# Values ahead of the projection of O in every pair of an attention and expert kernel

## The chip, the cores and the metric

The kernel runs on 1 core of a Trainium2 chip. The metric is the device time of one execution in microseconds. Before the change it was 297.25 us, the median of 3 runs (296.59 to 297.3).

## The reference

Inputs are x and a context, both (8, 512, 256) in float32, so 4096 tokens of 256 channels. First a gated cross-attention, then a gated layer of 8 experts with one expert per token:

```
x = x + tanh(g_xattn[0]) * xattn(layernorm(x), ctx)
x = x + tanh(g_ffn[0])   * ffn(layernorm(x))

xattn:  Q = (x @ Wq.T).reshape(b, l, 16, 16).swapaxes(-2, -1)      # K, V of the context alike
        qk = einsum('blih,bljh->blij', Q, K) / 4
        valued = einsum('blij,bljh->blih', softmax(qk, -1), V)
        return valued.swapaxes(-2, -1).reshape(b, l, 256) @ Wo.T
ffn:    idx = argmax(softmax(x @ Wg + bg))
        out = W2[idx] applied to gelu(x @ W1[idx] + b1[idx]), + b2[idx]
```

The attention is of each token by itself: for every token a 16 x 16 matrix of the 16 channels of a head against each other, summed over the 16 heads.

## The kernel before, in words

The 4096 tokens are 32 tiles of 128, taken as 16 pairs of tiles. Each engine has its own program, a list of slots, one for each pair k; an engine's slot works on several pairs at different stages, and semaphores tie the engines together. `slots` (L260) writes the first ones out, runs a hardware loop over the middle ones (for TensorE slots 2 to 13, two slots in each turn of the loop; for VectorE slots 6 to 13, four in each turn) and hands the last two pairs, 14 and 15, to a function `end()` written out by hand. The order of the calls in a slot is the order of execution on that engine.

TensorE's slot k (L498):

- `scores(k)` (L430): 64 matmuls into the bank `so`, each with weights of 128 rows and 32 columns (token blocks of Q) and a moving operand of 128 columns of K, which SyncE has spread by DMA into a block-diagonal tile `kb`.
- `project_kv(k + 2, q, 0)` (L394): K and V of the first tile of a later pair, 2 matmuls of 512 columns into `pr` (the trace shows each float32 matmul as two instructions, so 4 there).
- `transpose_o(k - 1)` (L464), the turned, divided values of the preceding pair, into `to`.
- `project_q(k + 1)` (L417), with the gate's columns, 264 columns into `qo`.
- `transpose_a(k)` (L443), the exponentials turned into `tr`.
- in odd slots `ranks(batch)` (L487): small bf16 matmuls that count, for a batch of two pairs, the rank of each token in its expert, into the bank `av`.
- `project_kv(k + 2, q, 1)`: the second tile.
- `project_o(k - 1)` (L476): the projection of O of the preceding pair, 264 columns, into `qo`. It waits for the copy of the turned values (`ot_out`) and for ScalarE to have read Q out of `qo` (`qn_done`).
- `values(k)` (L450): 64 matmuls into `av`, each again with weights 32 columns wide (the attention) and V's block-diagonal tile `vb` moving. It waits for ScalarE's copy of the attention (`at_out`, L670), for the turn of the preceding values out of `av` (`om_done`), in odd slots for the ranks to have been read out of `av` (`rank_read`), and for the DMAs of `vb`.

ScalarE's slot k: exponentials of k, copy of the turned O of k - 1 (L675), Q of k + 1 scaled out of `qo` (L656), copy of the attention of k (L670).

VectorE's slot k (L1065): turn the values of k - 1 out of `av` (`turn_o`, L858); the statistics of the rows of k - 2 (`stats_1`, `stats_2`, L872, L878); `largest(k)` and `shift(k)` of the scores (L828, L833); sums, their inverse and its turn; in odd slots the seven steps that pick the expert (`pick_1` to `pick_7`, L890 to L922, the last writes the one-hot rows `oh_b` that `ranks` reads); `turn_q(k + 1)` (L819), which the next scores need; in odd slots `read_ranks` and `place_1` (L924, L929); statistics of x; turn K and V of k + 2 out of `pr` (L798, L804); last `residual(k - 1)` (L863), which adds x to the gated projection of O, read from `qo`, and writes the rows `xs`.

GpSimd's slot k (L1285): divides the turned values by the sums (L287), takes the powers for the layer norms, and scatters the rows to HBM by expert with an indirect DMA. SyncE spreads K and V into the block-diagonal tiles (L314, L320; the spread of V waits for `av_done`) and loads the experts' weights.

The bank `qo` is used by turns: `project_q(k + 1)` waits until `residual(k - 2)` has read it (L420).

After the 16 pairs follow 39 blocks of 128 rows, each through its expert (`expert_slot`).

Of the kernel before, what the change touches and what calls it, by code (L numbers as in the profile page):

```python
# [81 lines left out]
def flamingo_block(nc, x, x_t, ctx_t, g_x, g_f, w_kv, w_qg, w_o, wo_t, bg, w1b, w2, b2, consts, out):  # L82
# [14 lines left out]
    with ExitStack() as stack:  # L97
# [175 lines left out]
        def has(k, shift):  # L273

            return not isinstance(k, int) or 0 <= k + shift < pairs
# [117 lines left out]
        def _(pe):  # L393
# [56 lines left out]
            def values(n, i, batch):  # L450
                pe.wait_ge(at_out, n + 1)
                wait(pe, om_done, n)
                if batch is not None:
                    pe.wait_ge(rank_read, 2 * batch + 2)
                for r in range(4):
                    for u in range(2):
                        for q in range(4):
                            b = 16 * u + 4 * q + r
                            last = pe.matmul(av[32 * q:32 * q + 32, r * P:(r + 1) * P],  # L459
                                             lhsT=at[:, 4 * r + q, u:u + 2, :].rearrange("p a b -> p (a b)"),  # L460
                                             rhs=vb[i][:, :, H * b:H * b + H], start=(u == 0), stop=(u == 1))
                last.then_inc(av_done, 1)
# [13 lines left out]
            def project_o(n):  # L476

                pe.wait_ge(ot_out, n + 1)
                if not isinstance(n, int) or n < last_pair - 2:
                    pe.wait_ge(qn_done, n + 3)  # L480
                else:
                    pe.wait_ge(res_step, 3 * (n - 1) + 1)
                if isinstance(n, int) and n == 0:
                    pe.wait_ge(wog_ok, 1)
                project_264(ot, wog, qo, wo_done)
# [12 lines left out]
            def slot(k, q, t):  # L498
                pe.wait_ge(*landed(kb_in, q, t, 0, SPREAD))
                scores(k, q)  # L500
                if has(k, 2):
                    pe.wait_ge(*landed(ct_in, q, t, 2, 16))
                    pe.wait_ge(yk_out, k + 2)
                    pe.wait_ge(yv_out, k + 2)
                    project_kv(k + 2, q, 0)
                if has(k, -1):
                    transpose_o(k - 1)
                if has(k, 1):
                    pe.wait_ge(*landed(xt_in, q, t, 1, 16))
                    project_q(k + 1, 1 - q)  # L510
                transpose_a(k)
                batch = t - 1 if q == 1 and has(k, -3) else None
                if batch is not None:
                    ranks(batch)
                if has(k, 2):
                    project_kv(k + 2, q, 1)
                if has(k, -1):
                    project_o(k - 1)
                if isinstance(k, int) and k == 0:
                    wo_gates()  # L520
                pe.wait_ge(*landed(vb_in, q, t, 0, SPREAD))
                values(k, q, batch)

            def wo_gates():
                pe.wait_ge(wo_in, 32)
# [254 lines left out]
        def _(dve):  # L780
# [38 lines left out]
            def turn_q(n):  # L819
                dve.wait_ge(qn_done, n + 1)  # L820
                wait(dve, score_done, n)
                dve.transpose(y_q[:, :, 0:3:2, :].rearrange("p a u i -> p i u a"),  # L822
                              q_n[:].rearrange("p s (h i) -> p i s h", h=H)).then_inc(yq_out, 1)
# [39 lines left out]
            def residual(n, j):  # L863

                wait(dve, routed, 32 * (n - 3) if not isinstance(n, int) or n > 3 else 0)
                if isinstance(n, int) and n == 0:
                    dve.wait_ge(tanh_ok, 1)
                dve.wait_ge(wo_done, n + 1)
                dve.scalar_tensor_tensor(rows_of(j)[:, :, 0:DE], qo[:].rearrange("p (s c) -> p s c", s=2)[:, :, 0:DE],
                                         tg[:, 0:1], x_sb[:, bass.ds(2 * n, 2), :], ALU.mult, ALU.add).then_inc(res_step, 1)  # L870

            def stats_1(n, j):  # L872
                dve.wait_ge(res_step, 3 * n + 1)
                for s in range(2):
                    last = dve.bn_stats(st1[:, s, :], rows_of(j)[:, s, 0:D])  # L875
                last.then_inc(res_step, 1)
# [52 lines left out]
            def place_1(m):  # L929

                dve.wait_ge(rank_read, 2 * m + 1)
                dve.tensor_tensor(base[:], rank_ps(m, 4 * E, 5 * E), base[:], ALU.add).then_inc(rank_read, 1)
                dve.tensor_tensor(rb[:], rb[:], oh_b[:, 0:4, :], ALU.mult).then_inc(pos_step, 1)
# [131 lines left out]
            def slot(k, c, t):  # L1065

                batch = t - 1 if c % 2 == 1 and has(k, -3) else None
                q = c % 2
                j1, j2, rows_b = (c - 1) % 4, (c - 2) % 4, xs[(c - 3) % 4 // 2]
                if has(k, -1):  # L1070
                    turn_o(k - 1)
                if has(k, -2):
                    stats_1(k - 2, j2)
                    stats_2(k - 2, j2)
                largest(k)
                shift(k)
                sums(k)
                if batch is not None:
                    pick_1(batch, rows_b)
                invert(k)  # L1080
                if batch is not None:
                    pick_2(batch)
                turn_inverse(k)
                if batch is not None:
                    pick_3(batch)
                    pick_4(batch)
                    pick_5(batch)
                    pick_6(batch)
                    pick_7(batch)
                if has(k, 1):  # L1090
                    turn_q(k + 1)
                if batch is not None:
                    read_ranks(batch)
                    place_1(batch)
                if has(k, 2):
                    stats_x_1(k + 2, q, t + 1)
                if batch is not None:
                    place_2(batch)
                    place_3(batch)
                if has(k, 2):  # L1100
                    wait_k(q, t)
                    turn_k(k + 2, q)
                    stats_x_2(k + 2)
                    wait_v(q, t)
                    turn_v(k + 2, q)
                if isinstance(k, int) and k == 0:
                    setup_late()
                if has(k, -1):
                    residual(k - 1, j1)

            def end():
                n, m = last_pair - 1, last_batch - 1
                turn_o(n - 1)
                stats_1(n - 2, (n - 2) % 4)
                stats_2(n - 2, (n - 2) % 4)
                largest(n)
                shift(n)
                tab_1(0, m)
                sums(n)
                tab_2(0)  # L1120
                invert(n)
                tab_3(0)
                turn_inverse(n)
                tab_4(0)
                tab_5(0)
                turn_q(n + 1)
                tab_6(0)
                residual(n - 1, (n - 1) % 4)
                tab_7(0)
                tab_8(0)  # L1130
                tab_9(0)
                tab_10(0)
                turn_o(n)
                stats_1(n - 1, (n - 1) % 4)
                stats_2(n - 1, (n - 1) % 4)
                largest(n + 1)
                shift(n + 1)
                taken_1()
                norm_b(0, 0, 0)
                taken_2()  # L1140
                norm_b(1, 1, 0)
                taken_3()
                sums(n + 1)
                pick_1(m, xs[m % 2])
                invert(n + 1)
                pick_2(m)
                turn_inverse(n + 1)
                pick_3(m)
                residual(n, n % 4)
                pick_4(m)  # L1150
                pick_5(m)
                pick_6(m)
                pick_7(m)
                turn_o(n + 1)
                divide(dve, n + 1)
                norm_b(2, 2, 0)
                read_ranks(m)
                place_1(m)
                stats_1(n, n % 4)
                place_2(m)  # L1160
                stats_2(n, n % 4)
                place_3(m)
                norm_b(3, 3, 0)
                residual(n + 1, (n + 1) % 4)
                stats_1(n + 1, (n + 1) % 4)
                stats_2(n + 1, (n + 1) % 4)
# [220 lines left out]
```

## Time and profile before

| | us |
|---|---|
| median of 3 runs | 297.25 |
| the profiled execution, as timed | 296.6 |
| its span, first to last instruction | 294.8 |
| TensorE busy | 277.0 |
| VectorE busy | 210.7 |
| GpSimd busy | 130.3 |
| ScalarE busy | 103.9 |
| mean granted TensorE clock | 0.992 |

The profiled execution is one run of its own; its time is 1.8 us more than its span. Starts of instructions are measured. The ends of matmuls are modelled, so groups of matmuls are best compared from the start of one group to the start of the next.

### The profile page before, as it was taken

What the parts mean: (1) busy time and instruction counts of PE and PEld (TensorE: products, weight loads), DVE (VectorE), ACT (ScalarE), POOL (GpSimd) and SP (SyncE); (2) the same over time, 40 slices, a digit from 0 to 9 for tenths busy, and PEclk for the clock granted to TensorE, in tenths of its full rate; (3) what the DMA queues carried; (4) which work ended last, traced back from release to release, by engine and by line L of the source; (5) the groups of instructions that cost most, each with busy time, mean ns of one, the idle gap of its engine ahead of it and who ended that gap; (6) DMA issues with size and microseconds to landing.
All of it is one profiled execution on the core that took longest, in us unless ns stands there. A gap on an engine that the chain in (4) does not pass through costs nothing.

```text
span 294.8 us, 9824 instructions
## 1 busy us (share of the span) xinstructions
PE 277.0 (94%) x3181; PEld 218.5 (74%) x3182; DVE 210.7 (71%) x611; ACT 103.9 (35%) x258; POOL 130.3 (44%) x157
## 2 busy tenths in 40 slices
PE   8999999999999999999999999978798999999970
PEld 7667777677776876777767778867687999999950
DVE  6677667777796786887778679886588766666650
ACT  2111311302303113031131230355565777777730
POOL 9513032153533615426245253623666645544551
PEclk9999999999999999999999999999999999999996
DMA  7765345476664755757746733432244544444210
GB/s 265 244 170 158 84 126 164 105 220 158 192 184 138 224 148 190 216 106 224 207 122 214 219 94 103 128 97 71 98 132 148 174 142 113 114 123 127 74 56 0
DMA packets 30955, 43.25 MB, mean 147 GB/s; under 512 B 7629, under 2 KB 17998, under 8 KB 30928
## 3 DMA queue, kind: packets, MB, share of 16 engines
q1 hardware_dynamic: 17744, 21.49, 27.0%
q10 hardware_dynamic: 9776, 12.85, 14.6%
q0 software_dynamic: 3408, 8.59, 8.2%
q8 instruction: 12, 0.20, 0.3%
q14 instruction: 15, 0.12, 0.2%
HBM read 24.83 MB, written 10.60 MB: 120 GB/s over the span
## 4 chain that ended last, share of the span: by engine, by line
PE 71%; DVE 14%; issue 6%; POOL 2%; ACT 2%; DMA 1%; DVEq 1%; POOLq 0%
PE ps_qo L413 15%; PE ps_pr L397 15%; PE ps_av L459 10%; PE ps_so L438 5%; PE ps_tr L608 5%; PE ps_so L608 5%; PE ps_to L620 4%; PE ps_av L620 4%; PE ps_pr L596 3%; DVE sb_st L875 2%; PE ps_to L472 2%; PE ps_pr L405 2%; PE ps_tr L447 2%; DVE sb_pe_x L837 1%; DVE sb_mx L831 1%
## 5 line engine op out<-in xcount | busy, mean ns | idle before, releaser
L397 PE MATMUL ps_pr<-sb_wkv,sb_ct 128*128 128x512 f32 x120 | 58.2, 608 | 0.2 <-DVE sb_y_v L805 0.2
L668 ACT ACTIVATE sb_pe_x<-sb_pe_x 128x512 f32<-128x512 f32 x16 | 10.1, 631 | 112.0 <-DVE sb_pe_x L837 103.9
L1267 POOL TENSOR_SCALAR sb_ve<-sb_mv 128x2 f32<-128x2 f32 x16 | 3.5, 219 | 79.3 <-DVE sb_mv L795 76.2
L1282 POOL DMA_INDIRECT routed_rows<-sb_xs,sb_pos_i x32 | 32.5, 1017 | 8.3 <-issue 7.7
L397 PEld LDWEIGHTS ps_pr<-sb_wkv,sb_ct 128*128 128x128 f32 x120 | 20.5, 189 | 17.9 <-issue 17.6
L413 PE MATMUL ps_qo<-sb_wog,sb_ot 128*128 128x264 f32 x128 | 31.4, 388 | 1.3 <-ACT sb_ot L679 1.3
L413 PEld LDWEIGHTS ps_qo<-sb_wog,sb_ot 128*128 128x128 f32 x128 | 24.1, 190 | 11.3 <-issue 6.2
L459 PE MATMUL ps_av<-sb_vb,sb_at 128*32 128x128 f32 x1024 | 31.3, 274 | 0.3 <-issue 0.3
L438 PE MATMUL ps_so<-sb_kb,sb_y_q 128*32 128x128 f32 x1024 | 31.0, 273 | 0.0
L459 PEld LDWEIGHTS ps_av<-sb_vb,sb_at 128*32 128x32 f32 x1024 | 27.0, 110 | 5.3 <-issue 5.3
L292 POOL TENSOR_TENSOR sb_cn<-sb_om,sb_rt 128x512 f32<-128x512 f32 x15 | 19.3, 1288 | 23.5 <-DVE sb_om L861 23.5
L413 PE MATMUL ps_qo<-sb_wqg_c,sb_xt 128*128 128x264 f32 x120 | 29.3, 387 | 0.0
L822 DVE STREAM_TRANSPOSE sb_y_q<-sb_q_n 128x512 f32<-128x512 f32 x16 | 17.4, 1090 | 16.5 <-ACT sb_q_n L663 16.4
L438 PEld LDWEIGHTS ps_so<-sb_kb,sb_y_q 128*32 128x32 f32 x1024 | 27.8, 110 | 1.4 <-issue 0.9
L733 ACT COPY sb_kb<-sb_w_all 128x514 f32 x39 | 24.2, 621 | 12.6 <-issue 12.6
L1320 POOL DMA_INDIRECT out_rows<-sb_y_k,sb_tok_i x20 | 19.7, 985 | 17.5 <-DVE sb_y_k L1063 14.2
L1320 POOL DMA_INDIRECT out_rows<-sb_q_n,sb_tok_i x19 | 18.6, 979 | 17.2 <-DVE sb_q_n L1063 14.3
L413 PEld LDWEIGHTS ps_qo<-sb_wqg_c,sb_xt 128*128 128x128 f32 x120 | 21.7, 190 | 3.8 <-issue 0.5
L608 PE MATMUL ps_so<-sb_ct,sb_kb 128*128 128x128 f32 x160 | 21.2, 275 | 0.0
L620 PE MATMUL ps_av<-sb_w,sb_ht 128*128 x80 | 20.7, 381 | 0.0
L620 PE MATMUL ps_to<-sb_w,sb_ht 128*128 x76 | 19.7, 382 | 0.6 <-ACT sb_ht L741 0.6
L608 PE MATMUL ps_tr<-sb_ct,sb_kb 128*128 128x128 f32 x152 | 20.2, 276 | 0.0
(147 smaller groups left out, 488.3 us busy)
## 6 DMA issues: line engine op xcount, KB each, us to landing
sb_x<-x_in ACTq DMA_DIRECT2D x16, 256.0 KB, 3.5
sb_kb<-sb_y_k SPq DMA_DIRECT2D x124, 32.0 KB
sb_vb<-sb_y_v SPq DMA_DIRECT2D x124, 32.0 KB
sb_ct<-ctx_in ACTq DMA_DIRECT2D x14, 256.0 KB, 3.0
sb_xt<-xt_in_ ACTq DMA_DIRECT2D x14, 256.0 KB, 4.7
sb_xb<-routed_rows SPq DMA_DIRECT2D x25, 134.0 KB, 2.2
sb_w_all<-w_in_ SPq DMA_DIRECT2D x4, 514.0 KB
sb_w<-w_in SPq DMA_DIRECT2D x4, 512.0 KB
```

Of the source, the lines that this page charges most:

```text
L292: eng.tensor_tensor(cn[:].rearrange("p u h i -> p h u i"), om[:].rearrange("p h (u i) -> p h u i", u=2), rt[:].rearrange("p (u i) -> p u i ...
L397: last = pe.matmul(pr[:, s * 512:(s + 1) * 512], lhsT=ct[i][:, kc, s, :], rhs=wkv[:, :, kc, :], start=(kc == 0), stop=(kc == KC - 1))
L413: last = pe.matmul(dst[:, s * 512:s * 512 + DE], lhsT=src[:, kc, s, :], rhs=w[:, kc, :], start=(kc == 0), stop=(kc == KC - 1))
L438: last = pe.matmul(so[32 * q:32 * q + 32, r * P:(r + 1) * P], lhsT=y_q[:, 4 * q + r, u:u + 2, :].rearrange("p a b -> p (a b)"), rhs=kb[i][ ...
L459: last = pe.matmul(av[32 * q:32 * q + 32, r * P:(r + 1) * P], lhsT=at[:, 4 * r + q, u:u + 2, :].rearrange("p a b -> p (a b)"), rhs=vb[i][: ...
L608: last = pe.matmul(h_ps[i][:, ic * P:(ic + 1) * P], lhsT=w1_sb[q % W1_RING][:, kc * D + ic * P:kc * D + (ic + 1) * P], rhs=xbt[i][:, kc, : ...
L620: last = pe.matmul(y_ps[i], lhsT=ht[i][:, ic, :], rhs=w2_sb[:, bass.ds(ex, 1), ic, :].rearrange("p a d -> p (a d)"), start=(ic == 0), stop ...
L668: act.activation(pe_x[:], pe_x[:], ACT.Exp, scale=float(H) ** -0.5).then_inc(exp_done, 1)
L733: act.copy(w1_sb[q % W1_RING], w1_all[:, bass.ds(ex, 1), :].rearrange("p a f -> p (a f)")).then_inc(w1_done, 1)
L822: dve.transpose(y_q[:, :, 0:3:2, :].rearrange("p a u i -> p i u a"), q_n[:].rearrange("p s (h i) -> p i s h", h=H)).then_inc(yq_out, 1)
L1282: pool.indirect_dma_start(rows, bass.IndirectOffsetOnAxis(ap=pos_i[:, 2 * (j % 2) + s:2 * (j % 2) + s + 1], axis=0), rows_of(j)[:, s, :], ...
L1320: pool.indirect_dma_start(out, bass.IndirectOffsetOnAxis(ap=tok_i[j][:, 0:1], axis=0), yf[j], None, bounds_check=tokens - 1, oob_is_err=Fa ...
```

## The change

On TensorE `values(k)` is issued ahead of `project_o(k - 1)`, in all slots that have both (k = 1 to 13). On VectorE the residual of a pair moves from the end of one slot to the next slot, behind `turn_o` and ahead of the statistics that read it, and `read_ranks` and `place_1` are issued ahead of `turn_q`. In the written end one residual is added in the same place. Nothing is computed differently.

```diff
@@ TensorE, slot
                 if has(k, 2):
                     project_kv(k + 2, q, 1)
-                if has(k, -1):
-                    project_o(k - 1)
                 if isinstance(k, int) and k == 0:
                     wo_gates()
                 pe.wait_ge(*landed(vb_in, q, t, 0, SPREAD))
                 values(k, q, batch)
+                if has(k, -1):
+                    project_o(k - 1)
@@ VectorE, slot
-                j1, j2, rows_b = (c - 1) % 4, (c - 2) % 4, xs[(c - 3) % 4 // 2]
+                j2, rows_b = (c - 2) % 4, xs[(c - 3) % 4 // 2]
                 if has(k, -1):
                     turn_o(k - 1)
                 if has(k, -2):
+                    residual(k - 2, j2)
                     stats_1(k - 2, j2)
                     stats_2(k - 2, j2)
                 largest(k)
...
-                if has(k, 1):
-                    turn_q(k + 1)
                 if batch is not None:
                     read_ranks(batch)
                     place_1(batch)
+                if has(k, 1):
+                    turn_q(k + 1)
...
                     turn_v(k + 2, q)
                 if isinstance(k, int) and k == 0:
                     setup_late()
-                if has(k, -1):
-                    residual(k - 1, j1)
 
             def end():
                 n, m = last_pair - 1, last_batch - 1
                 turn_o(n - 1)
+                residual(n - 2, (n - 2) % 4)
                 stats_1(n - 2, (n - 2) % 4)
```

## Rows read from the trace of the kernel before

**Rows 1.** The page: the chain that ended last, by engine.

```profile
PE 71%; DVE 14%; issue 6%; POOL 2%; ACT 2%; DMA 1%; DVEq 1%; POOLq 0%
```

**Rows 2.** Timeline of TensorE, two slots: start us, us, engine, line, operation, tiles.

```profile
109.79 1.95 PE L438 MATMUL ps_so<-sb_kb,sb_y_q 128*32 128x128 f32 x64
111.67 1.98 PE L397 MATMUL ps_pr<-sb_wkv,sb_ct 128*128 128x512 f32 x4
113.49 0.60 PE L472 MATMUL ps_to<-sb_cst,sb_cn 128*128 128x128 f32 x4
113.93 1.95 PE L413 MATMUL ps_qo<-sb_wqg_c,sb_xt 128*128 128x264 f32 x8
115.71 0.60 PE L447 MATMUL ps_tr<-sb_cst,sb_pe_x 128*128 128x128 f32 x4
116.15 1.88 PE L397 MATMUL ps_pr<-sb_wkv,sb_ct 128*128 128x512 f32 x4
117.87 1.94 PE L413 MATMUL ps_qo<-sb_wog,sb_ot 128*128 128x264 f32 x8
119.74 1.95 PE L459 MATMUL ps_av<-sb_vb,sb_at 128*32 128x128 f32 x64
121.51 1.93 PE L438 MATMUL ps_so<-sb_kb,sb_y_q 128*32 128x128 f32 x64
123.37 1.98 PE L397 MATMUL ps_pr<-sb_wkv,sb_ct 128*128 128x512 f32 x4
...
128.22 1.96 PE L397 MATMUL ps_pr<-sb_wkv,sb_ct 128*128 128x512 f32 x4
...
131.90 1.96 PE L459 MATMUL ps_av<-sb_vb,sb_at 128*32 128x128 f32 x64
133.70 0.32 PE L438 MATMUL ps_so<-sb_kb,sb_y_q 128*32 128x128 f32 x4
```

**Rows 3.** Waits: who waited for whom, us in total, times, the longest.

```profile
DVE sb_om L861 <- PE ps_av L459: 7.7, 14, 0.8
...
PEld ps_av L492 <- DVE sb_oh_b L922: 1.9, 6, 0.3
```

**Rows 4.** Timeline of TensorE at the first scores.

```profile
14.79 1.02 PE L397 MATMUL ps_pr<-sb_wkv,sb_ct 128*128 128x512 f32 x2
15.74 0.97 PE L438 MATMUL ps_so<-sb_kb,sb_y_q 128*32 128x128 f32 x28
```

**Rows 5.** Timeline of TensorE in the written end: O, then values.

```profile
186.52 2.05 PE L413 MATMUL ps_qo<-sb_wog,sb_ot 128*128 128x264 f32 x8 [0.16 <-ACT sb_ot L679]
188.50 1.96 PE L459 MATMUL ps_av<-sb_vb,sb_at 128*32 128x128 f32 x64
```

**Rows 6.** Timeline of VectorE across the start of a slot.

```profile
109.16 0.69 DVE L869 SCALAR_TENSOR_TENSOR sb_xs<-ps_qo,sb_tg,sb_x 128x528 f32<-128x528 f32 x1
110.08 0.72 DVE L861 STREAM_TRANSPOSE sb_om<-ps_av 128x512 f32<-128x512 f32 x1 [0.23 <-PE ps_av L459]
110.72 0.71 DVE L875 BATCH_NORM_STATS2 sb_st<-sb_xs 128x6 f32<-128x256 f32 x2
...
111.80 0.69 DVE L831 TENSOR_REDUCE sb_mx<-ps_so 128x32 f32<-128x512 f32 x1
```

**Rows 7.** Timeline of the last O group and the residual behind it.

```profile
202.60 2.05 PE L413 MATMUL ps_qo<-sb_wog,sb_ot 128*128 128x264 f32 x8 [0.46 <-ACT sb_ot L679]
...
204.75 0.77 DVE L869 SCALAR_TENSOR_TENSOR sb_xs<-ps_qo,sb_tg,sb_x 128x528 f32<-128x528 f32 x1 [1.36 <-PE ps_qo L413]
205.56 0.75 DVE L875 BATCH_NORM_STATS2 sb_st<-sb_xs 128x6 f32<-128x256 f32 x2
```

**Rows 8.** Timeline of ScalarE: the copy of the attention.

```profile
116.82 0.60 ACT L673 COPY sb_at<-ps_tr 128x512 f32<-128x512 f32 x1
```

**Rows 9.** Timeline of VectorE in a slot with ranks: turn of Q, ranks read.

```profile
128.65 1.09 DVE L822 STREAM_TRANSPOSE sb_y_q<-sb_q_n 128x512 f32<-128x512 f32 x1 [0.62 <-ACT sb_q_n L663]
129.64 0.14 DVE L927 TENSOR_TENSOR sb_rb<-ps_av,sb_base 128x32 f32<-128x32 f32 x1
```

## The prediction

> **What bounds the kernel now.** I read the page first: TensorE is busy for 277.0 of 294.8 us, and in the chain of work that ended last it holds 71%, VectorE 14% [rows 1]. So the question is what fills TensorE in one pair, and the timeline of TensorE alone answers it: in the loop one group of matmuls starts where the one before lets it, for slots on end [rows 2]. Here and below I take start to next start, since starts are measured and the ends of matmuls modelled. One slot without ranks, from the values at 119.74 back to the order of the code: second half of K/V 116.15 to 117.87 (1.72), projection of O to 119.74 (1.87), values to 121.51 (1.77), scores to 123.37 (1.86); ahead of them first half of K/V 1.82, turn of O 0.44, projection of Q 1.78, turn of the attention 0.44. In steady state the only waits of TensorE that the table of waits names are those of the ranks for the one-hot rows: 1.9 us, 6 times, 0.3 at most [rows 3]. VectorE waits 7.7 us in 14 waits for the values before it turns them [rows 3], but that is idle time of an engine that is not the bound, and what follows those turns is looked at below.
>
> **What the rows show of a seam.** The two groups of 64 matmuls (scores, values) use weights 32 columns wide ("128*32" in the rows), all others of the slot 128 wide. Compare groups of equal form. Eight matmuls of 264 columns take 1.78 where the turn of the attention follows (113.93 to 115.71) and 1.87 where the values follow (117.87 to 119.74): +0.09 at a seam from wide to narrow. Values followed by scores: 1.77. Scores followed by K/V: 1.86; first K/V after them: 1.82 against 1.72 for the second (111.67 to 113.49 against 116.15 to 117.87). So narrow to wide costs 0.11 on the group that ends (1.86 - 1.77, and 0.02 that the values pay for their exposed first weights) and 0.10 on the first wide one. Narrow to narrow (values to scores) costs nothing; wide to wide (turn of the attention to K/V, K/V to O) costs nothing, with waits at these seams as well as at the others, so it is the width and not the semaphore.  A pair of seams is 0.09 + 0.02 + 0.11 + 0.10 = 0.32 to 0.33 us. Today each slot has one pair.
>
> **The change, part by part.** (1) TensorE: K/V, O, values, scores becomes K/V, values, O, scores. O, wide, now stands between the two narrow groups that touched; there are two pairs of seams. The four groups after the change:
> - K/V followed by values: 1.72 + 0.09 = 1.81. K/V of 512 columns ahead of a narrow group is seen once, at the start: two matmuls from 14.79 to 15.74, 0.95 where 2 x 0.43 = 0.86 [rows 4]: the same 0.09.
> - values with both seams: 1.885, as the scores between a wide group on each side (109.79 to 111.67, which is 1.88).
> - O with both seams: 1.78 + 0.10 + 0.09 = 1.97. Eight matmuls at 186.52, whose first weights are as exposed and which the values follow at 188.50, took 1.98 [rows 5].
> - scores with both seams: 1.885.
>
> Sum 7.555, against 7.22 (1.72 + 1.87 + 1.77 + 1.86) where the seam of values and scores lies inside the loop's body: +0.335. Where the loop turns between them, the values take 1.80 (131.90 to 133.70 [rows 2]) and the scores after them 1.885, since the jump back already exposes the first weights; 64 matmul pairs at 27 ns each leave the jump no cover, O's eight long ones will. There 7.275 becomes 7.555: +0.28. The O projection moves in 13 slots (k = 1 to 13; slots 14 and 15 are written out and stay). Five of them (k = 3, 5, 7, 9, 11) have the jump behind the values: 8 x 0.335 + 5 x 0.28 = 4.1 us. All of it is on the path that sets the end, because TensorE waits for nothing in which it could be hidden: the ranks' wait counts from the end of the scores (below), and the added time lies ahead of the scores.
>
> (2) Does something that TensorE waited for go? The ranks' wait of 1.9/6 = 0.3 comes from the chain scores, largest, shift, exponentials, sums, picks, one-hot row. VectorE starts the largest at 111.80, and there the scores' last matmul is just over (the next group starts at 111.67). Today its chain ahead is turn of the values 110.08, statistics 110.72, largest 111.80 [rows 6]: 0.29, 0.93 and 2.01 after the scores' start (109.79). Afterwards the turn of the values starts as soon as the turn of V is through, about where the residual starts now (109.16), 0.9 earlier; but the residual waits for O, which ends right at the scores' start. At the end of the pairs the residual starts 2.15 us after the last O group began (202.60 to 204.75) [rows 7], which by the 1.77 to 1.78 of such a group without seams, and 0.10 for its exposed first weights, is 0.27 after the next wide group could start, so about 0.18 after scores that start 0.09 later; the statistics come 0.81 behind it [rows 7]. That gives statistics at 0.99 and, 1.08 behind them as today, the largest at 2.07; or at 2.01, if today's 1.08 holds a wait for the scores. So the ranks' wait stays, 0 to 0.06 longer in 6 slots: 0 to 0.4. I take 0, nearest to the row in which the scores and VectorE come out together. The idle time that VectorE loses ahead of the turn goes to the residual's wait. Everything else behind the turn (GpSimd's division, TensorE's turn of O at 113.49) gains cover only, and nobody on the path asks for it.
>
> (3) Values 1.87 earlier, covers. They need the copied attention: the copy is at 116.82 for 0.60, done at 117.42 [rows 8], and the values could start at 117.96: 0.5 left, so no wait. In slots with ranks they need the ranks read. Today turning Q starts at 128.65 and the ranks are read from 129.64 on, the values start at 131.90 [rows 2, 9]; they would start at 128.22 + 1.80 + 0.09 = 130.11. The read and the update of the base behind it take some 0.3 to 0.4; moved ahead of Q they are over by about 129, which leaves a microsecond; without that move they would end as the values want to start. Turning Q starts some 0.3 later and its successor where it does now: scores wait for Q only 4 us on. Cost 0. SyncE's spreads of V wait for the values two pairs back, now done earlier; the DMAs issued are the same.
>
> (4) Residual from the end of one VectorE slot to the next: same instructions, same count. It frees the bank for the projection of Q 0.9 after the scores' start at the latest; that projection starts 4.1 after it. In the written end one residual moves likewise, with the same cover.
>
> **Sum.** 4.1 (seams) + 0 (ranks' wait) + 0 (covers) = 4.1 us, and 4.5 with the upper end of the ranks' wait. The profiled execution took 296.6 (294.8 of span and 1.8 around it), which is 0.65 under the median 297.25 of three runs. With the change: span 298.9, that execution 300.7, median 297.25 + 4.1 = 301.3.
>
> The Trainium skill, TensorEngine Tiling (Array Packing), section Tiling Modes, says that changing the tiling mode, and not just the tile, drains TensorE; that speaks against this change, and the rows agree on where it costs. The Trainium skill, TensorE: Matmul & The Clock Gate, section Step-by-step: what each phase is for, puts a drain at some 128 cycles; at 2.4 GHz that is 53 ns, and two more drains in 13 slots would be an estimate of 1.4 us and 298.6. The rows have 0.33 a slot.
>
> **Rivals.**
> - *Faster.* The place is the seam from scores to ranks: if the largest is held by VectorE today and not by the scores, the earlier turn of the values lets it start at once, the ranks' wait goes (6 x 0.25 = 1.5) and the jump's 0.05 in five slots (0.3): -1.8. This wins only if the new pair of seams costs under 0.14 a slot, as it would if O's weights could be loaded during the values. For it: the largest starts within 0.02 of when VectorE is free. Against: it is as near to the scores' end, and every narrow to wide seam of the rows costs 0.2. Time 295.4.
> - *The ranks' wait goes and the seams are paid*: 4.1 - 1.5 = +2.6, 299.9.
> - *The drains are paid and the weight loads are not*: O's first weights could load during the last values, as wide weights do behind wide matmuls. Then 0.09 + 0.11 = 0.20 a slot stays: 2.6, less 5 x 0.05 at the jumps: +2.3, 299.6. Against it: the K/V load behind the scores is exposed in each slot (0.10).
> - *A new wait takes over*: the cover of 0.5 ahead of the values is gone, because the copy of the attention queues behind the two scalings of Q on ScalarE. Each 0.2 past it in the 7 slots without ranks is 1.4: 302.7.
> - *No effect*, if some other engine set the period: against it stands TensorE's gapless timeline. 297.25.
>
> **Chances.** Forecast 0.78 (its own range 300.4 to 302.1), ranks' wait gone 0.03, drains alone 0.06, new wait 0.04, no effect 0.03, faster 0.06. What a measurement here can tell from no change is 0.3%, 0.9 us. Of the drains alone and of the faster case a little falls inside it. Faster 0.05, same 0.06, slower 0.89. Range 299.4 to 302.6: it takes in the ranks' case and the drains', and nearly the new wait.
>
> **What would show it.** In the changed profile the O group takes 1.97 from start to start, the values 1.88, K/V ahead of them 1.81, and the sum over the four groups is 7.55; slots of 12.05 without ranks and 12.45 with them. The residual on VectorE waits for O about 0.2 to 0.4 a slot; the ranks still wait 0.2 to 0.3. I am wrong if O follows the values without its first weights exposed, if the values show a wait for ScalarE, or if the largest moves against the scores' end by over 0.1.

## The result and the profile after

The changed kernel takes 302.16 us, the median of 12 runs (299.75 to 302.47); the kernel before, run beside it, 297.73 (295.9 to 299.82). The ratio is 1.0125, 95% interval 1.0092 to 1.0157: slower by 3.7 us, between 2.7 and 4.7. The medians themselves stand 4.4 apart. Each kernel also has runs some 2.3 us apart; the last section shows a part of the kernel whose length varies by as much.

The profiled execution of the changed kernel took 300.2 us, its span is 298.4. First its page: TensorE, and the chain that ended last, by engine.

```profile
PE 279.8 (94%) x3181; PEld 216.1 (72%) x3182; DVE 211.5 (71%) x611; ACT 104.0 (35%) x258; POOL 130.9 (44%) x157
...
PE 71%; DVE 15%; issue 5%; ACT 2%; POOL 2%; DMA 1%; DVEq 1%; POOLq 0%
```

The page says almost nothing: shares within a point of those before [rows 1], 2.8 us more of TensorE. The timeline of TensorE over one slot with ranks, slot 7, says it (start us, us, engine, line, operation, tiles):

```profile
94.83 1.96 PE L459 MATMUL ps_av<-sb_vb,sb_at 128*32 128x128 f32 x64
96.71 0.49 PE L413 MATMUL ps_qo<-sb_wog,sb_ot 128*128 128x264 f32 x1
...
98.69 1.95 PE L438 MATMUL ps_so<-sb_kb,sb_y_q 128*32 128x128 f32 x64
100.58 1.98 PE L397 MATMUL ps_pr<-sb_wkv,sb_ct 128*128 128x512 f32 x4
...
104.62 0.60 PE L447 MATMUL ps_tr<-sb_cst,sb_pe_x 128*128 128x128 f32 x4
105.47 0.19 PE L492 MATMUL ps_av<-sb_oh_b,sb_tri 128*128 128x40 bf16 x1 [0.26 <-DVE sb_oh_b L922]
105.51 0.24 PE L494 MATMUL ps_av<-sb_oh_b,sb_ones 128*128 128x32 bf16 x4
105.61 1.96 PE L397 MATMUL ps_pr<-sb_wkv,sb_ct 128*128 128x512 f32 x4
107.50 1.96 PE L459 MATMUL ps_av<-sb_vb,sb_at 128*32 128x128 f32 x64
```

From start to start the values take 1.88 (1.77 in [rows 2]), O 1.98 (1.87), the scores 1.88 to 1.89 (1.86), and K/V ahead of the values 1.89 in this slot (1.80 in a slot with ranks before). In slots 7, 9, 11 and 13 there is one more thing: the ranks' matmul stands 0.79 to 0.86 behind the turn of the attention (104.62 to 105.47 here), where it stood 0.67 to 0.69 behind it before.

What a seam does is seen in the rows of the weight loads (engine PEld), beside the starts of the matmuls that use them. In the kernel before:

```profile
117.44 0.19 PEld L413 LDWEIGHTS ps_qo<-sb_wog,sb_ot 128*128 128x128 f32 x1 [0.24 <-issue]
119.74 1.69 PEld L459 LDWEIGHTS ps_av<-sb_vb,sb_at 128*32 128x32 f32 x64 [0.34 <-issue]
121.40 1.77 PEld L438 LDWEIGHTS ps_so<-sb_kb,sb_y_q 128*32 128x32 f32 x64
```

and in the changed one:

```profile
96.71 1.63 PEld L413 LDWEIGHTS ps_qo<-sb_wog,sb_ot 128*128 128x128 f32 x8 [0.20 <-issue]
98.69 0.38 PEld L438 LDWEIGHTS ps_so<-sb_kb,sb_y_q 128*32 128x32 f32 x16 [0.34 <-issue]
```

Before, behind a group of its own width, the first weights of O were loaded 0.43 ahead of its first matmul (117.87 in [rows 2]), and those of the scores 0.11 ahead (121.51). Behind a group of the other width the first load and the first matmul start together: the values before (119.74), O and the scores now (96.71, 98.69). So O has lost the head start of its first weights in every slot, and the scores wherever no jump of the loop stood between the values and them.

To keep runs comparable I use one stretch below, from the start of the scores of pair 1 to the start of the scores of pair 14. It holds all 13 moved projections and neither the loading of the first tiles nor the experts, and the granted clock is at its full level in all of it, in every run. Kernels with the same order on TensorE agree on it within 0.04 us (155.21 and 155.25, 159.81 and 159.84). It went from 155.2 to 159.8 us: +4.6. By groups, summed over the 13 slots, start to start: values +1.24, O +1.36, K/V ahead of the values +1.21, scores +0.17, together the seams, 3.98; and +0.62 ahead of the ranks.

### The profile page after: what moved, and what is told of

Same layout as the page of the kernel before. It is cut to its first block, busy times and chain, and to the rows that moved or that the text cites. A ratio compares the mean times of both kernels' runs of the same rounds, so it can differ in the third digit from the quotient of the medians.

```text
span 298.4 us, 9826 instructions
## 1 busy us (share of the span) xinstructions
PE 279.8 (94%) x3181; PEld 216.1 (72%) x3182; DVE 211.5 (71%) x611; ACT 104.0 (35%) x258; POOL 130.9 (44%) x157
## 4 chain that ended last, share of the span: by engine, by line
PE 71%; DVE 15%; issue 5%; ACT 2%; POOL 2%; DMA 1%; DVEq 1%; POOLq 0%; ACTq 0%
PE ps_qo L413 15%; PE ps_pr L397 15%; PE ps_av L459 10%; PE ps_to L620 5%; PE ps_tr L608 5%; PE ps_so L608 5%; PE ps_av L620 5%; PE ps_so L438 4%; PE ps_pr L596 3%; DVE sb_xs L869 2%; DVE sb_st L875 2%; DVE sb_pe_x L837 2%; PE ps_to L472 1%; DMA sb_ct<-ctx_in 1%; DVE sb_mx L831 1%
## 5 line engine op out<-in xcount | busy, mean ns | idle before, releaser
L413 PE MATMUL ps_qo<-sb_wog,sb_ot 128*128 128x264 f32 x128 | 32.8, 399 | 1.3 <-ACT sb_ot L679 1.3
L438 PEld LDWEIGHTS ps_so<-sb_kb,sb_y_q 128*32 128x32 f32 x1024 | 27.1, 110 | 5.2 <-issue 5.2
L413 PEld LDWEIGHTS ps_qo<-sb_wog,sb_ot 128*128 128x128 f32 x128 | 23.0, 189 | 7.7 <-issue 2.6
L1320 POOL DMA_INDIRECT out_rows<-sb_q_n,sb_tok_i x19 | 18.6, 980 | 17.2 <-DVE sb_q_n L1063 14.3
L869 DVE SCALAR_TENSOR_TENSOR sb_xs<-ps_qo,sb_tg,sb_x 128x528 f32<-128x528 f32 x16 | 12.3, 768 | 13.5 <-PE ps_qo L413 13.5
```

The lines of the kernel that those rows point to most:

```text
L413: last = pe.matmul(dst[:, s * 512:s * 512 + DE], lhsT=src[:, kc, s, :], rhs=w[:, kc, :], start=(kc == 0), stop=(kc == KC - 1))
L438: last = pe.matmul(so[32 * q:32 * q + 32, r * P:(r + 1) * P], lhsT=y_q[:, 4 * q + r, u:u + 2, :].rearrange("p a b -> p (a b)"), rhs=kb[i][ ...
L1320: pool.indirect_dma_start(out, bass.IndirectOffsetOnAxis(ap=tok_i[j][:, 0:1], axis=0), yf[j], None, bounds_check=tokens - 1, oob_is_err=Fa ...
```

## The experiments

**Is a seam what it was taken for?** Four kernels put one extra small matmul into each of the 13 slots of the kernel before (TensorE's order not changed otherwise), with weights 128 or 32 columns wide, at one of two places. Each of the four ran once.

```diff
+            def probe(w):
+                pe.matmul(so[0:w, 0:8], lhsT=mean_w[:, 0:w], rhs=mean_w[:, 0:8], start=True, stop=True)
...
                 if has(k, -1):
+                    probe(w)               # place A: between K/V and O, both wide
                     project_o(k - 1)
...
                 values(k, q, batch)
+                if has(k, -1):
+                    probe(w)               # place B: between values and scores, both narrow
```

Wide, place B. 

> Kernel before, with one extra float32 matmul of 8 columns (two instructions, result unused) whose weights are 128 columns wide, put between the values and the next scores in the 13 slots in which O moves. Read on the stretch from the scores of pair 1 to the scores of pair 14, 155.2 us before. Theory of the seams: the matmul itself costs two weight loads, 0.22 us, and it opens a second pair of seams of 0.33: 0.55 a slot, 7.1 in all, less up to 0.4 at the loop's jumps; stretch 162. Rival (the seams of the trace come from semaphore waits or from what the group after computes, not from the width of the weights): 0.22 a slot, 2.9 in all, stretch 158.1, the same as for this matmul between two wide groups.

Wide, place A. 

> The control: the same wide matmul of 8 columns, put between the second K/V group and O, both wide. Both theories: 0.22 us a slot, 2.9 in all, stretch 158.1. Above 0.35 a slot the control fails and the comparison says less.

Narrow, place B. 

> The same matmul with weights 32 columns wide, between the values and the next scores, both narrow. Theory of the seams: only its own two instructions, 0.05 to 0.1 us a slot, about 1 in all, stretch 156.2. Rival (any group that is put between costs a restart of the queue, whatever its width): about 0.4 a slot, stretch 160.

Narrow, place A. 

> The narrow matmul between the second K/V group and O, both wide. Theory of the seams: its own 0.05 to 0.1 us and a new pair of seams, 0.33: 0.4 a slot, 5.0 in all, stretch 160.3. Rival (width does not matter): as between narrow groups, about 1 in all.

| weights of the probe | between narrow groups | between wide groups |
|---|---|---|
| wide | 160.8, +5.6, 0.43 a slot | 158.2, +3.0, 0.23 a slot |
| narrow | 155.9, +0.7, 0.05 a slot | 159.8, +4.6, 0.36 a slot |

The numbers are the stretch, its growth over 155.2, and that by 13. The timeline of TensorE with the wide probe between values and scores:

```profile
87.35 1.95 PE L459 MATMUL ps_av<-sb_vb,sb_at 128*32 128x128 f32 x64
89.23 0.39 PE L499 MATMUL ps_so<-sb_mean_w 128*128 128x8 f32 x2
89.55 1.95 PE L438 MATMUL ps_so<-sb_kb,sb_y_q 128*32 128x128 f32 x64
91.44 1.98 PE L397 MATMUL ps_pr<-sb_wkv,sb_ct 128*128 128x512 f32 x4
```

and with the narrow one between K/V and O:

```profile
84.63 0.59 PE L397 MATMUL ps_pr<-sb_wkv,sb_ct 128*128 128x512 f32 x1
85.15 0.23 PE L499 MATMUL ps_so<-sb_mean_w 128*32 128x8 f32 x2
85.31 2.05 PE L413 MATMUL ps_qo<-sb_wog,sb_ot 128*128 128x264 f32 x8
87.29 1.96 PE L459 MATMUL ps_av<-sb_vb,sb_at 128*32 128x128 f32 x64
```

The narrow pair is the cleanest: the same two instructions cost 0.03 us between narrow groups (the growth of 0.67 also holds 0.33 more of the ranks' wait, because the largest starts 0.02 later) and 0.36 between wide ones. The difference, 0.33, is the pair of seams as the prediction had it. In the rows the 0.36 is K/V ahead of the probe, longer by 0.09 (its last instruction takes 0.52 from start to start, 84.63 to 85.15, where it takes 0.43 otherwise), the 0.16 of the probe itself, and O at 1.98 instead of 1.87 (85.31 to 87.29). The probe brings no wait of its own in either place, and the cheaper place for the narrow probe is the dearer one for the wide probe; so the rival, waits or a restart of the queue at any group that is put between, is out. The wide probe shows 0.20 between its two places, not 0.33: that expectation missed by 1.2 us of stretch. Two wide matmuls of 8 columns are paced by their weight loads anyway (0.14 for the probe and 0.08 on O behind it in the control), so it may be that the exposed load of the seam is partly in the control already; I did not test that.

**The two engines' parts alone.**

```diff
 e1: the diff's part of TensorE on the kernel before
 e2: the diff's parts of VectorE on the kernel before
```

> TensorE's part of the change alone: values ahead of O; VectorE as in the kernel before (residual at the end of its slot, ranks read behind the turn of Q). Theory: the seams cost their 4.0 us as in the changed kernel, and VectorE now holds the turn of the values behind a residual that waits for O, so turn, statistics and largest start later: residual 0.1 to 0.3 after the scores' start, turn 0.7 later, largest about 2.7 after the scores' start instead of 2.0. In the 6 slots with ranks these come 0.7 later: 4.2 more. Values with ranks also wait for the read behind the turn of Q, 0.1 to 0.2 in 6 slots. Sum about +8.5: 306 against 297.7. Rival (VectorE's order hides nothing): as the changed kernel, +4.4.

Ratio 1.0351, interval 1.0284 to 1.0419; 10.4 us slower; stretch 162.3, +7.1. The seams are the same as in the changed kernel within 0.01, and the ranks' wait grows by 3.1 (I had 4.2). The largest is 0.4 to 0.6 later than before instead of 0.7. The profiled execution is 6.5 us above that of the kernel before, near the stretch; the interval of the ratio, 8.4 to 12.4 us, lies above both, and I have no profile of the longer runs to say what they add.

> VectorE's part of the change alone, TensorE in the order of the kernel before. No new seam. Theory: the residual now stands between the turn of the values and the statistics and is ready, so the largest comes 0.7 later than the scores allow; the 6 slots with ranks pay it: 6 x 0.7 = 4.2, and in slots without ranks the transposes of the attention still have their cover of 1.7. About 302. Rival (VectorE has slack at this place): no change, 297.7.

Ratio 1.0204, interval 1.0144 to 1.0265; 6.1 us slower; stretch 160.0, +4.8, of which 4.7 are ahead of the ranks. VectorE in that kernel, at the start of a slot with ranks (the scores began at 100.55), and the waits of TensorE for the one-hot rows (us, times, longest):

```profile
100.87 0.72 DVE L861 STREAM_TRANSPOSE sb_om<-ps_av 128x512 f32<-128x512 f32 x1 [1.22 <-PE ps_av L459]
101.51 0.73 DVE L869 SCALAR_TENSOR_TENSOR sb_xs<-ps_qo,sb_tg,sb_x 128x528 f32<-128x528 f32 x1
102.27 0.75 DVE L875 BATCH_NORM_STATS2 sb_st<-sb_xs 128x6 f32<-128x256 f32 x2
103.17 0.25 DVE L881 BATCH_NORM_AGGREGATE sb_xs<-sb_st 128x2 f32<-128x6 f32 x2 [0.15 <-DVE sb_st L875]
103.34 0.66 DVE L831 TENSOR_REDUCE sb_mx<-ps_so 128x32 f32<-128x512 f32 x1
```

```profile
PE ps_av L492 <- DVE sb_oh_b L922: 5.2, 6, 0.9
```

The residual stands with 0.76 between the turn and the statistics, and the largest starts 2.47 after the turn where [rows 6] has 1.72. So each part alone is worse than both together: the residual's place and O's place belong to each other. VectorE has no slack between the turn of the values and the largest in slots with ranks.

**The ranks read ahead of the turn of Q.**

```diff
 e3: on the kernel before              e4: undone in the changed kernel
-    turn_q(k + 1)                     -    read_ranks(batch); place_1(batch)
     read_ranks(batch); place_1(batch)      turn_q(k + 1)
+    turn_q(k + 1)                     +    read_ranks(batch); place_1(batch)
```

> The kernel before with only the read of the ranks moved ahead of the turn of Q. Theory: nothing on the path asks for it, the turn of Q starts 0.2 to 0.3 later with 4 us of cover; stretch 155.2, no change in time. Rival (VectorE has no slack behind the turn of Q): the largest of the next slot comes later and the stretch grows by 0.5 or more.

Ratio 1.0011, interval 0.9972 to 1.005; stretch 155.25 against 155.21. No change, as the theory had it.

> The changed kernel with the read of the ranks put back behind the turn of Q. Theory: the read is then over 1.3 to 1.4 us after the one-hot rows' matmuls, while the values want to start 2.0 after them: no wait, or 0.1 to 0.2 in 6 slots at most. Stretch 159.8 to 160.8. Rival (the read ahead of Q is what makes the change bearable): the values wait 0.5 or more in 6 slots, stretch 163.

Ratio 1.0138, interval 1.0073 to 1.0202; stretch 159.84 against 159.81 in the changed kernel. K/V ahead of the values takes 1.90 and 1.91 in two of the slots instead of 1.89: a wait of 0.01 and 0.02 is all that is left of the values' need for the read. This part of the change does nothing either way; my 0.1 to 0.2 was its upper bound.

**The 0.62 us ahead of the ranks.** In the changed kernel the largest starts 0.34 to 0.38 us after the start of the scores' last matmul in slots 2 to 5, as before, and 0.48 to 0.51 in slots 6 to 13. VectorE's slots 6 to 13 are those of its hardware loop. The line of the residual in the changed kernel (the view lists instructions of the line, with durations in ns min/median/max, and what the engine was idle for):

```profile
L869 DVE SCALAR_TENSOR_TENSOR sb_xs<-ps_qo,sb_tg,sb_x x16: 758/768/771, 37.8 to 208.4; 128x528 f32<-128x528 f32 x16
L869 DVEq FUSED_REGOPS  x8: 69/75/100, 86.8 to 172.9; - x8
its engine sat idle before it (us, times) until:
  PE ps_qo L413: 13.5, 14
```

It now waits for O in 14 slots, 13.5 us in all; and in the 8 slots of the loop a register operation (FUSED_REGOPS) stands on the same line, which I take to compute the address of x for the pair; in slot 7 it starts at 98.87, behind that wait (over at 98.80) and ahead of the residual (99.00). The residual starts 0.30 to 0.33 after the scores' start there and 0.11 to 0.19 in the written slots (0.18 was predicted for all). The kernel with TensorE's part alone shows both within one loop: in its slots 6 and 10 the residual has no register operation behind its wait and starts 0.18 after the scores, in the other six it has one and starts 0.30 to 0.31 after them. VectorE from there on, in the slot of the first fence:

```profile
99.00 0.77 DVE L869 SCALAR_TENSOR_TENSOR sb_xs<-ps_qo,sb_tg,sb_x 128x528 f32<-128x528 f32 x1 [1.01 <-PE ps_qo L413]
99.80 0.75 DVE L875 BATCH_NORM_STATS2 sb_st<-sb_xs 128x6 f32<-128x256 f32 x2
100.71 0.25 DVE L881 BATCH_NORM_AGGREGATE sb_xs<-sb_st 128x2 f32<-128x6 f32 x2 [0.15 <-DVE sb_st L875]
100.87 0.66 DVE L831 TENSOR_REDUCE sb_mx<-ps_so 128x32 f32<-128x512 f32 x1
```

From residual to largest VectorE idles only for the 0.15 in which the aggregates wait for its own statistics: the chain is VectorE's alone, and TensorE pays its lateness at 105.47. Two runs tried to take it out.

```diff
 e5, on the changed kernel
                     stats_1(k - 2, j2)
-                    stats_2(k - 2, j2)
                 largest(k)
                 shift(k)
+                if has(k, -2):
+                    stats_2(k - 2, j2)
```

> The changed kernel with the aggregates of the rows moved behind the shift of the scores, so that the largest no longer waits for them. Theory: the extra 0.62 us of the ranks' wait in the changed kernel comes from the residual, which waits for O, holding up the largest by 0.15; with about 0.3 taken out of that chain the largest starts 0.34 after the scores' last matmul again, and the ranks' wait falls back to that of the kernel before: stretch from the scores of pair 1 to those of pair 14 159.2 instead of 159.8. Part of it may be lost where the picks then wait for GpSimd's powers (0 to 0.3 a slot with ranks). Rival (the ranks' wait grew for another reason, for instance the picks): stretch 159.8 or more.

Ratio 1.0211, interval 1.0146 to 1.0275; stretch 160.6, not 159.2. The largest did go back to 0.34 in every slot, and the ranks' wait still grew, by 0.8 us over the changed kernel. This is slot 5 of that kernel on VectorE:

```profile
76.18 0.69 DVE L831 TENSOR_REDUCE sb_mx<-ps_so 128x32 f32<-128x512 f32 x1 [0.36 <-PE ps_so L438]
...
77.58 0.24 DVE L881 BATCH_NORM_AGGREGATE sb_xs<-sb_st 128x2 f32<-128x6 f32 x2
78.36 0.69 DVE L843 TENSOR_REDUCE sb_sm<-sb_pe_x 128x32 f32<-128x512 f32 x1 [0.54 <-ACT sb_pe_x L668]
79.42 0.19 DVE L893 TENSOR_TENSOR sb_lg<-sb_xs 128x32 f32<-128x32 f32 x1 [0.37 <-POOL sb_xs L1277]
```

The first pick waits for GpSimd's power of the very statistics that were moved back. In this slot it starts 1.06 behind the sums instead of 0.60, in the slots of the loop 0.69 to 0.79. The largest came back, as expected, but the wait went to the next thing on the chain, for which I had named 0 to 0.3 a slot and counted on less. By its stretch this run came out on the side of its rival (159.8 or more), so it does not show what the ranks' wait grew from; the next one does.

```diff
 e9, on the changed kernel
-            slots(dve, pre, slot, end, first=6, step=4)
+            slots(dve, pre, slot, end, first=10, step=4)
```

> The changed kernel, with VectorE's slots 6 to 9 written out instead of run by its hardware loop (slots 10 to 13 stay in the loop). Theory: in the changed kernel the largest starts 0.34 us after the scores' last matmul in the written slots and 0.49 in the loop's, because there the row's address is computed from a register between the residual's wait for O and the residual itself, which lies on the path only since the residual waits. So in slots 6 to 9 the 0.49 becomes 0.34, and the ranks' wait in slots 7 and 9 falls by 0.12 to 0.18 each: stretch from the scores of pair 1 to those of pair 14 159.5 instead of 159.8; slots 10 to 13 stay at 0.49. Rival (the lateness comes from pairs or data further on, not from the loop): 0.49 in slots 6 to 9 too, stretch 159.8.

Ratio 1.0109, interval 1.0073 to 1.0145; stretch 159.56 against 159.81. The largest stands at 0.37 in slots 6 to 8, and also at 0.37 in slots 10 to 13, which I had expected to stay at 0.49. The line of the residual again:

```profile
L869 DVE SCALAR_TENSOR_TENSOR sb_xs<-ps_qo,sb_tg,sb_x x16: 759/768/774, 40.5 to 210.8; 128x528 f32<-128x528 f32 x16
its engine sat idle before it (us, times) until:
  PE ps_qo L413: 13.0, 14
```

The register operations are gone altogether: with one turn left in the loop the addresses can be constants. That is more than the run was meant to change, and it says the same thing: without the register operation behind the wait the residual starts 0.18 after the scores, and the largest is 0.11 to 0.14 earlier in all of these slots but slot 9. Ahead of the ranks slots 7, 11 and 13 take 0.71 instead of 0.83 to 0.86; of their growth over the kernel before (0.67 to 0.69) 0.03 is left, with the largest at 0.37 instead of 0.34. Slot 9, the last ahead of the loop, took 0.95: its largest started 0.25 later than in the others, after 0.17 in which VectorE waited for nothing that the profile shows, and that took back 0.15 of the 0.40 gained in the other three. Why is open.

**A version without the wait for the ranks.** TensorE waits about 0.24 us for the one-hot rows in each slot with ranks of the kernel before, and 0.23 to 0.42 in the changed one. The second K/V group needs nothing of the ranks.

```diff
 e6, on the kernel before
-                if batch is not None:
-                    ranks(batch)
                 if has(k, 2):
                     project_kv(k + 2, q, 1)
+                if batch is not None:
+                    ranks(batch)
 e10: the same, and on VectorE
-                if batch is not None:
-                    read_ranks(batch)
-                    place_1(batch)
                 if has(k, 2):
                     stats_x_1(k + 2, q, t + 1)
+                if batch is not None:
+                    read_ranks(batch)
+                    place_1(batch)
```

> The kernel before with the ranks moved behind the second K/V group in the 6 slots that have them. Theory: the one-hot rows are ready by then, so TensorE's wait of 0.24 goes in each, 1.5 us in all, and the values still start 1.8 later, with the ranks read in time. 296.2 against 297.7; stretch 153.8 against 155.2. Rival: the read on VectorE now waits for the ranks ahead of the turns of K and V, and what is behind it makes the time up: 297.7 or above.

> The kernel before with the ranks behind the second K/V group, and the read of the ranks behind the first statistics of x, so that VectorE doesn't wait for the ranks. Theory: TensorE is as in the run with the ranks moved alone, stretch 153.7 against 155.2 before, and the values still find the ranks read; 1.5 us faster than the kernel before, 296.2 where that takes 297.7. Rival (the gain was chance of one profile): stretch 155.2.

e6: ratio 0.9964, interval 0.9925 to 1.0003 (12 runs); stretch 153.67, -1.54. e10: ratio 0.9955, interval 0.992 to 0.999 (11 runs; a twelfth, the profiled one, took 299.12 and is left out of the ratio); stretch 153.73, -1.48. TensorE in e6:

```profile
102.02 0.60 PE L447 MATMUL ps_tr<-sb_cst,sb_pe_x 128*128 128x128 f32 x4
102.45 1.88 PE L397 MATMUL ps_pr<-sb_wkv,sb_ct 128*128 128x512 f32 x4
104.17 0.18 PE L492 MATMUL ps_av<-sb_oh_b,sb_tri 128*128 128x40 bf16 x1
104.20 0.24 PE L494 MATMUL ps_av<-sb_oh_b,sb_ones 128*128 128x32 bf16 x4
104.30 2.03 PE L413 MATMUL ps_qo<-sb_wog,sb_ot 128*128 128x264 f32 x8
```

Every group starts where the one before lets it; the wait is gone from these six slots. The gain in the stretch is the size of that wait. Over the whole kernel e10 is faster than the kernel before by 0.1 to 0.8%, and the interval of e6 just reaches 1. That e10 beats e6 isn't shown; the intervals overlap and the stretches agree within 0.06 us.

## Why the prediction was right, and where it missed

- *TensorE bounds the pairs, without a gap.* Right: the growth of the stretch is the sum of the growth of TensorE's groups and of one wait.
- *The seams.* K/V 1.81 predicted, 1.81 measured; values 1.885 and 1.88; O 1.97 and 1.98; scores 1.885 and 1.88. Predicted 4.1 us in 13 slots, measured 3.98. The jump of the loop no longer costs anything (values 1.88 in all 13 slots, where five of them took 1.80 to 1.88 before), as predicted; the first jump had cost 0.08 more than the one I priced (1.88 against 1.80), and that is most of the difference of the sum.
- *The ranks' wait, taken as 0, bounded by 0 to 0.4.* This is the step that missed. It measured +0.62, above its upper end; slots with ranks were to take 12.45 and took 12.49 in the written part, 12.61 to 12.67 in the loop. The prediction's own sign for it came in: the largest moved by 0.14 to 0.18 against the scores' end in slots 6 to 13, and over 0.1 was to mean a wrong step. The start of the residual after the scores, 0.18, was read from the written end of the kernel, where addresses are constants. In VectorE's loop the register operation behind the wait costs 0.12 to 0.13 more, which e9 took away; there the largest starts 2.05 after the scores, inside the 2.01 to 2.07 of the prediction. In slots 3 and 5, written ones, the wait grew by less than 0.01. I used a row of the written part as the price for slots of a loop.
- *The residual waits for O 0.2 to 0.4 a slot.* Missed, at no cost: it waits 13.5 us in 14 slots, about 1.0 each. I had the turn of the values start 0.6 ahead of the scores, where the residual stood; it starts 1.3 to 1.5 ahead of them, and VectorE idles from there until O is done.
- *The covers of the earlier values.* Right: no wait for the copied attention (0.54 us were left in the tightest slots, 0.5 predicted), and e4 shows that the read of the ranks would have held them by 0.02 at most even in its old place. "They would end as the values want to start" was right to 0.02.
- *The time.* 301.3 predicted, 302.16 measured; seams and wait together are 4.6 in the stretch, against 4.1. The ratio puts it at 3.7 (2.7 to 4.7).
- *The rivals.* Faster, or the ranks' wait gone, by an earlier largest: out, it came later. The drains alone: out, as O's first weights are exposed and it takes 1.97 to 1.98 in all 13 slots. A new wait for the copied attention: out, none is seen. No effect: out by the interval.

The Trainium skill, TensorEngine Tiling (Array Packing), section Tiling Modes, says that changing the tiling mode drains TensorE; the trace agrees that such a change costs time, and puts 0.33 us on a pair of changes between float32 groups with 32 and with 128 columns of weights. The estimate from the drain of some 128 cycles in the Trainium skill, TensorE: Matmul & The Clock Gate, section Step-by-step: what each phase is for, was 1.4 us in all; the measured 3.98 decides. The rows show that the first weights of O and of the scores no longer run ahead; how the 3.98 divides between a drain and these loads no run here shows.

## What to carry to other kernels

Keep groups of matmuls with narrow weights next to each other on TensorE, and count the changes of width when you reorder: each pair costs 0.33 us here, three quarters of a K/V instruction of 512 columns (0.43), and it is read off a trace by comparing groups of the same form from start to start with different neighbours. Moving work in front of a wait is worth nothing where the engine that bounds the kernel has no gap. When a moved instruction begins to wait inside a hardware loop, price its start from a slot of that loop, since a register operation behind the wait comes onto the path; and look for the real gap first: here it was 0.24 us ahead of the ranks, and it went with a swap of two neighbours of the same width.

## What the runs showed of the hardware

The start of the kernel varies in length. The first eight projections of 256 columns, in the changed kernel and in e4, on TensorE:

```profile
5.02 1.99 PE L405 MATMUL ps_pr<-sb_wkv,sb_ct 128*128 128x256 f32 x8 [0.64 <-DMA sb_ct<-ctx_in]
6.85 1.05 PE L546 MATMUL ps_qo<-sb_wqg,sb_mean_w 128*128 128x264 f32 x4
```

```profile
5.21 3.75 PE L405 MATMUL ps_pr<-sb_wkv,sb_ct 128*128 128x256 f32 x8 [0.82 <-DMA sb_wkv<-wkv_in]
8.75 1.56 PE L546 MATMUL ps_qo<-sb_wqg,sb_mean_w 128*128 128x264 f32 x4
```

From start to start 1.83 against 3.54, for the same instructions after nearly the same wait, and the first scores begin at 15.05 against 17.45. It is the granted clock. The trace's first record of it is the rise to the full level (2.4 GHz), at 4.9 us in the changed kernel and at 9.8 in e4; ahead of that record the views of the profile print 1.00 though nothing is recorded there. In the kernel before the record stands at 6.9, in the middle of these eight, and their pace changes from 0.43 to 0.22 us apiece at that point (2.94 for the eight); that is the pace of the half level (1.2 GHz), then of the full one. In every kernel TensorE had run the same 14 short instructions from 1.03 us on and then waited for 0.2 to 0.8 us; the early rises stand at that wait, the late ones some 4 to 5 us behind it. Among the 14 profiles the rise comes at 4.2 to 4.9 in five, with the first scores at 14.7 to 15.1; at 6.9 and 7.0 in two, with 15.7 and 15.9; and at 9.2 to 10.4 in seven, with 17.2 to 17.8; changed and unchanged kernels are among the early and the late. It makes 2.4 of the 2.5 us between the profiled executions of e4 and of the changed kernel, which agree within 0.1 in the rest. That it also separates the runs of one kernel is likely and not shown, as each kernel was profiled once. And it is the larger part of why the span grew by 3.6 where the stretch grew by 4.6: 0.7 of that difference lies ahead of the first scores, the other 0.3 behind the stretch.

The same clock falls among the experts in some of the profiles. In e6's profile:

```profile
211.00:222.00 11.00, 9.57 (x49) 8.24 (x50) 8.65 (x42) 4.62 (x12) 6.16 (x8) 0.69 0.35 114
```

The columns are the stretch, its length, the busy times of the five engines, the granted clock (0.69), the DMA share and GB/s. The 0.69 is a mean of the two levels: the clock stood at its half level from 213.0 to 219.9, and once before from 192.6 to 196.0. From the scores of pair 14 to the end that run took 116.5 us, against 113.3 in the kernel before, whose clock stayed at 1.00 in the same window with TensorE busy for 8.70 of the 11 us. Seven of the 14 profiles show such a fall, the wide probe between wide groups among them (half level from 216.0 to 222.8, 114.9 us), whose ranks stand in their old place; so it does not hang on the edit, and the experiments are compared by the stretch ahead of it. Ahead of its two falls TensorE was busy in e6 for 4.8 of 6.6 us (from 186.0) and for 5.1 of 7.0 (from 206.0); in the like stretches the kernel before had 5.0 and 4.4, and its clock stayed. What decides on a fall is open.
